# Local attention with its own bank for v and a new order on TensorE, and a feed-forward layer whose two last column blocks share one matmul

**Profile.** One profiled execution on the slowest core, in us unless ns is written; L12 is line 12 of the kernel. 1 busy time (PEld: TensorE's weight loads), 2 busy tenths in 40 slices (PEclk: granted clock), 3 DMA queues, 4 the chain that ended last, 5 costly groups with the idle time before them and its releaser, 6 DMA issues. The chain is left out here.

```text
span 3318.3 us, 60912 instructions
## 1 busy us (share of the span) xinstructions
PE 2808.3 (85%) x20072; PEld 1975.9 (60%) x20073; DVE 1713.3 (52%) x4513; ACT 1110.2 (33%) x2546; POOL 664.9 (20%) x678
## 2 busy tenths in 40 slices
PE   4877785999999379997888888699978888886998
PEld 1456675999999256665555555445545555553554
DVE  4764445111111579997666666523236666663343
ACT  1640030222222233332455555411125555552111
POOL 0000030222222023332222222111012222221121
PEclk9989975999999689998999999899989999998999
DMA  2027552555555521111211111211111111111111
GB/s 56 32 80 221 169 160 83 173 185 179 182 181 180 170 81 33 33 33 44 68 45 52 48 52 51 64 46 32 38 61 52 52 46 50 48 48 48 61 51 35
DMA packets 230562, 275.37 MB, mean 83 GB/s; under 512 B 19610, under 2 KB 205235, under 8 KB 230326
## 3 DMA queue, kind: packets, MB, share of 16 engines
q1 hardware_dynamic: 206636, 236.13, 22.5%
q10 hardware_dynamic: 16906, 18.88, 1.9%
q0 software_dynamic: 6912, 18.88, 1.8%
HBM read 233.29 MB, written 40.54 MB: 83 GB/s over the span
## 5 line engine op out<-in xcount | busy, mean ns | idle before, releaser
L271 POOL TENSOR_TENSOR win_inv_norm<-win_norm,win_minus_half 128x8 f32<-128x8 f32 x128 | 232.0, 1831 | 811.1 <-ACT win_probs L309 803.3
L309 ACT ACTIVATE win_probs<-win_masked,win_bias,win_inv_norm 128x256 f32<-128x256 f32 x512 | 302.4, 593 | 90.7 <-DVE win_bias L417 90.7
L411 DVE CUSTOM_DVE_ANT_0 win_masked<-win_ps_s,win_mask 128x256 f32<-128x256 f32 x512 | 196.4, 421 | 164.6 <-issue 96.8
L2360 PEld LDWEIGHTS expert_ps_h<-expert_xT,first_high 128*128 128x128 f32 x2304 | 270.4, 193 | 5.5 <-issue 1.9
L2360 PE MATMUL expert_ps_h<-expert_xT,first_high 128*128 128x128 f32 x2304 | 271.0, 276 | 1.3 <-DVE expert_xT L2324 0.7
L494 PE MATMUL win_ps_qk<-last_w_qkv,win_hT 128*128 128x512 f32 x512 | 260.0, 632 | 1.1 <-issue 1.1
L2379 PE MATMUL expert_ps_y<-first_low,expert_hT 128*128 x1152 | 260.4, 379 | 0.0
L2379 PEld LDWEIGHTS expert_ps_y<-first_low,expert_hT 128*128 128x128 f32 x1152 | 213.3, 190 | 26.1
L800 ACT ACTIVATE ffn_act_g<-ffn_ps_g,ffn_bias_up 128x512 f32<-128x512 f32 x96 | 65.9, 686 | 425.1 <-PE ffn_ps_a L918 425.1
L501 PE MATMUL win_ps_v<-last_w_qkv,win_hT 128*128 128x512 f32 x256 | 126.5, 617 | 81.4 <-DVE win_y L440 81.4
L928 PE MATMUL ffn_ps_y<-last_w_down,ffn_hidden 128*128 128x256 f32 (+1 forms) x768 | 190.5, 394 | 0.0
(11 more groups left out here) (262 smaller groups left out, 5084.7 us busy)
## 6 DMA issues: line engine op xcount, KB each, us to landing
first_high<-expert_up SPq DMA_DIRECT2D x72, 1024.0 KB, 5.1
first_low<-taps_by_start SPq DMA_DIRECT2D x32, 576.0 KB, 5.1
first_low<-taps_by_start ACTq DMA_DIRECT2D x32, 576.0 KB, 5.2
win_inv_wide<-inv_rows SPq DMA_DIRECT2D x128, 128.0 KB, 3.1
first_low<-expert_down SPq DMA_DIRECT2D x8, 1024.0 KB
first_low<-out_rows SPq DMA_DIRECT2D x16, 512.0 KB, 8.5
win_rot<-rotary SPq DMA_DIRECT2D x64, 128.0 KB, 2.1
inner<-win_y SPq DMA_DIRECT2D x64, 128.0 KB, 1.7
```

The lines of the kernel that those rows point to most:

```text
L271: pool.tensor_tensor(inv_norm[u][:, a, :], norm2[:, a, :], minus_half[:, :], ALU.pow)\
L309: act.activation(probs[:, p % 2, j, :], masked[:, p % 2, j, :], ACT.Exp, bias=bias[:, p, j:j + 1], scale=inv_norm[u][:, 0, h:h + 1], accum ...
L411: dve.tensor_tensor_reduce(out=masked[:, p % 2, j, :], in0=ps_s[:, j, p % 2, :], in1=mask[:, which, :, :].rearrange("p a k -> p (a k)"), s ...
L2360: mm = pe.matmul(ps_h[:, u, n, f * P:(f + 1) * P], w_up[u][:, k, cols], xT[u][:, k, :], start=(k == 0), stop=(k == KT - 1))
```

**Old kernel.**

| what | value |
|---|---|
| time, median of 3 runs (lowest to highest) | 3326.78 us (3324.0 to 3332.95) |
| the profiled execution's own time, and its span | 3320.08 us, 3318.3 us |
| TensorE matmul busy, whole span | 2808.3 us (85%) |
| VectorE, ScalarE, GpSimd busy, whole span | 52%, 33%, 20% |
| attention, 1700 to 1900 us: busy TensorE, VectorE, ScalarE, GpSimd, of 200 us | 176.63, 134.73, 104.77, 52.13 us |
| feed-forward, 2200 to 2300 us: busy TensorE, VectorE, ScalarE, of 100 us | 99.83, 29.52, 16.70 us |
| granted TensorE clock in both stretches | 1.00 of full speed |

**Computes.**

```python
h = shift_token(x)
q, k, v = jnp.split(h @ wqkv, 3, axis=-1)        # to 8 heads of 64
q = l2norm(q) * qs;  k = l2norm(k) * ksc
q, k = rotary_xpos(q, k)
# local_attention: a window of 128 queries sees its own and the previous window
sim = jnp.einsum('bhwid,bhwjd->bhwij', q * 8, look_around(k))
attn = jax.nn.softmax(jnp.where(mask, -big, sim), axis=-1)
o = jnp.einsum('bhwij,bhwjd->bhwid', attn, look_around(v))
x = x + o @ wo
# feed-forward: hidden width 682 = 5 * 128 + 42
h = shift_token(x)
h = (h - mu) / jnp.sqrt(var + 1e-05) * lg + lb
a, g = jnp.split(h @ w1 + b1, 2, axis=-1)
x = x + (a * gelu(g)) @ w2 + b2
```

**Change tried.** In attention the output projection writes to half of the values' bank (`ps_y`) instead of v's bank, so v's projection no longer waits for the residual addition two tiles back. The sums' reciprocals are transposed into q's bank and are copied out by ScalarE instead of VectorE. VectorE scales the output of the tile before between the second and third masking, and takes the reciprocals ahead of k's rotation. TensorE's list is put in another order, and its end is: v's projection, the values, k's transposes, x's transposes. In the feed-forward layer, the last 42 columns of a and of g are laid side by side (a at 0, g at 64) in one padded weight block and go through one matmul of 106 columns; the down matmul of that block runs on all 128 rows, the padding being zero. The transposes of the next group move between the two halves of the down matmuls.

```diff
+        ps_y = ps_o[:, 0:DIM // P, :].rearrange("p a b -> p (a b)")
@@ scalar
-                    act.copy(pT[:, p, :, :], ps_T[:, int(p == 1), :, :]).then_inc(pT_sb.sem, 1)
+                    act.copy(pT[:, p, :, :], ps_T[:, p % 2, :, :]).then_inc(pT_sb.sem, 1)
+                def turned_inv(t, u):
+                    wait(act, inv_ps, t)
+                    wait(act, oT_done, t - 2)
+                    act.copy(inv_turned[u][:, :], ps_qk[0:HEADS, 0, 0:P]).then_inc(inv_sb.sem, 1)
...
                     exps(t, u, 3)
-                    pT_copy(t, 2)
                     if more:
                         turned_q(t + 1)
+                    pT_copy(t, 2)
+                    turned_inv(t, u)
                     pT_copy(t, 3)
@@ vector
                     mask_pair(t, u, 1, which)
+                    if not first(t):
+                        scale_o(t - 1, 1 - u, i + u - 1)
                     mask_pair(t, u, 2, which)
                     mask_pair(t, u, 3, which)
-                    if not first(t):
-                        scale_o(t - 1, 1 - u, i + u - 1)
...
                         add_residual(t - 1, 1 - u, i + u - 1)
+                    invert_total(t, u)
                     if more:
                         rotate(t + 1, 1 - u, 1)
-                    invert_total(t, u)
-                    if more:
                         normalise_k(t + 1, 1 - u)
-                    turned_inv(t, u)
-                    if more:
                         turned_k(t + 1, 1 - u)
@@ tensor
                 def project_v(t, u):
-                    wait(pe, y_done, t - 2)
+                    wait(pe, hT_sb, t)
+                    wait(pe, v_sb, t - 1)
...
                 def values(t):
                     wait(pe, v_sb, t)
-                    wait(pe, oT_done, t - 1)
+                    wait(pe, y_done, t - 1)
...
                 def turn_inv(t, u):
                     wait(pe, inv_done, t)
-                    wait(pe, pT_sb, t, 2)
                     if not last(t):
-                        wait(pe, qT_sb, t + 1)
-                    pe.transpose(ps_T[0:HEADS, 1, 0, :], inv_total[u][:, :], ident[:, :]).then_inc(inv_ps.sem, 1)
+                        wait(pe, sin_done, t + 1, 1)
+                    pe.transpose(ps_qk[0:HEADS, 0, 0:P], inv_total[u][:, :], ident[:, :]).then_inc(inv_ps.sem, 1)
...
                     scores(t, 1)
+                    pT_pair(t, 0, more)
                     if more:
                         project(t + 1, 1 - u, 1)
-                    pT_pair(t, 0, more)
                     pT_pair(t, 1, more)
                     if not first(t):
                         project_out(t - 1)
+                    if more:
+                        turn_q(t + 1)
                     pT_pair(t, 2, more)
+                    turn_inv(t, u)
+                    pT_pair(t, 3, more)
                     if more:
                         project_v(t + 1, 1 - u)
-                        turn_q(t + 1)
-                    pT_pair(t, 3, more)
-                    turn_inv(t, u)
+                    values(t)
                     if more:
                         turn_k(t + 1)
-                    values(t)
                     if more and not before_last(t):
                         turn_x(t + 2, u, i + 1)
@@ feed-forward, tensor
-                        for a, bank in ((1, ps_g), (0, ps_a)):
+                        whole = (HT - 1) * P
+                        for cols, bank in ((whole + f * P, ps_g), (f * P, ps_a)) if f < HT - 1 else ((UP_TAIL, ps_a),):
+                            m = P if f < HT - 1 else G_AT + TAIL
                             for k in range(KT):
...
-                    if more:
-                        transposed(g + 1)
                     for b in (0, 1):
+                        if b == 1 and more:
+                            transposed(g + 1)
...
-                                               hidden[0:rows(f), f, n * P:(n + 1) * P], w_down[0:rows(f), f, :],
+                                               hidden[:, f, n * P:(n + 1) * P], w_down[:, f, :],
```

More of the change, by code:

```diff
@@ L275, in _ @@
             def _(act):
-                for q in (hT_sb, v_sb, squared, qT_sb, exp_done, pT_sb):
+                for q in (hT_sb, v_sb, squared, qT_sb, exp_done, pT_sb, inv_sb):
                     q.prime(act)
@@ L350, in _ @@
                 for q in (normed2, norm_floor, cos_done, sin_done, turned_done, k_done, kT_sb, s_masked, bias_done,
-                          inv_done, inv_sb, oT_done, y_done):
+                          inv_done, oT_done, y_done):
                     q.prime(dve)
@@ L423, in invert_total @@
                     dve.reciprocal(inv_total[u][:, :], total[u][:, :]).then_inc(inv_done.sem, 1)
[L425 to L428, removed]
                 def scale_o(t, u, pair):
@@ L439, in add_residual @@
                     dve.wait_ge(res_loaded[u], (pair + 1) * DMA)
-                    dve.tensor_tensor(y[u][:, :], ps_v[:, 0:DIM], x_res[u][:, :], ALU.add).then_inc(y_done.sem, 1)
+                    dve.tensor_tensor(y[u][:, :], ps_y, x_res[u][:, :], ALU.add).then_inc(y_done.sem, 1)
                 rotate(0, 0, 0)
@@ L483, in turn_x @@
                     pe.wait_ge(x_loaded[u], (i + 1) * 3 * DMA)
-                    wait(pe, hT_sb, t - 1)
-                    wait(pe, inv_sb, t - 2)
+                    wait(pe, qT_sb, t - 1)
+                    wait(pe, pT_sb, t - 2)
                     pe.transpose(ps_T[:, 1, 0, :], x[u][:, 0:P], ident[:, :])
@@ L492, in project @@
                     wait(pe, sin_done, t - 1, a + 1)
+                    if a == 0:
+                        wait(pe, inv_sb, t - 2)
                     for k in range(KT):
@@ L517, in turn_k @@
                     wait(pe, k_done, t)
-                    wait(pe, pT_sb, t - 1)
+                    wait(pe, pT_sb, t - 1, 3)
                     for n in range(PAIRS):
@@ L542, in pT_pair @@
                         wait(pe, hT_sb, t + 1 if more else t)
-                        wait(pe, inv_sb, t - 1)
+                    elif p == 2 or not more:
+                        wait(pe, pT_sb, t, p - 1)
                     else:
-                        wait(pe, pT_sb, t, (1, 3)[p - 2])
+                        wait(pe, qT_sb, t + 1)
                     for n in range(4):
-                        mm = pe.transpose(ps_T[:, int(p == 1), n, :], probs[:, p % 2, n // 2, (n % 2) * P:(n % 2 + 1) * P],
+                        mm = pe.transpose(ps_T[:, p % 2, n, :], probs[:, p % 2, n // 2, (n % 2) * P:(n % 2 + 1) * P],
                                           ident[:, :])
@@ L566, in turn_inv @@
                     wait(pe, inv_done, t)
-                    wait(pe, pT_sb, t, 2)
                     if not last(t):
-                        wait(pe, qT_sb, t + 1)
-                    pe.transpose(ps_T[0:HEADS, 1, 0, :], inv_total[u][:, :], ident[:, :]).then_inc(inv_ps.sem, 1)
+                        wait(pe, sin_done, t + 1, 1)
+                    pe.transpose(ps_qk[0:HEADS, 0, 0:P], inv_total[u][:, :], ident[:, :]).then_inc(inv_ps.sem, 1)
                 def project_out(t):
                     wait(pe, oT_done, t)
-                    if not last(t):
-                        wait(pe, v_sb, t + 1)
                     for n in range(PAIRS):
-                        mm = pe.matmul(ps_v[:, 0:DIM], oT[:, n, :], w_o[:, n, :], start=(n == 0), stop=(n == PAIRS - 1))
+                        mm = pe.matmul(ps_y, oT[:, n, :], w_o[:, n, :], start=(n == 0), stop=(n == PAIRS - 1))
                     mm.then_inc(y_ps.sem, 1)
@@ L623 @@
 PSUM_F32 = 512
+TAIL = HIDDEN - (HT - 1) * P
+G_AT = 64
+UP_TAIL = 2 * (HT - 1) * P
 def load_ffn_weights(queue, w_up, w_down, w1, w2, loaded):
     whole = (HT - 1) * P
-    queue.dma_start(w_up[:, :, :], w1.rearrange("(k p) n -> p k n", p=P)).then_inc(loaded, DMA)
+    rows = w1.rearrange("(k p) n -> p k n", p=P)
+    for a in (0, 1):
+        queue.dma_start(w_up[:, :, a * whole:(a + 1) * whole], rows[:, :, a * HIDDEN:a * HIDDEN + whole]).then_inc(loaded, DMA)
+        queue.dma_start(w_up[:, :, UP_TAIL + a * G_AT:UP_TAIL + a * G_AT + TAIL],
+                        rows[:, :, a * HIDDEN + whole:(a + 1) * HIDDEN]).then_inc(loaded, DMA)
     queue.dma_start(w_down[:, 0:HT - 1, :], w2[0:whole, :].rearrange("(f p) d -> p f d", p=P)).then_inc(loaded, DMA)
-    queue.dma_start(w_down[0:HIDDEN - whole, HT - 1, :], w2[whole:HIDDEN, :]).then_inc(loaded, DMA)
+    queue.dma_start(w_down[0:TAIL, HT - 1, :], w2[whole:HIDDEN, :]).then_inc(loaded, DMA)
 def gated_ffn(nc, layer, x_in, x_out, w_up, w_down, weights_in, b1, b2, ln_gain, ln_bias, ident_dram, x_block=None,
@@ L645, in gated_ffn @@
         bias_up = s.sbuf("bias_up", [P, 2, HT])
+        bias_tail = s.sbuf("bias_tail", [P, 2, HT])
         bias_down = s.sbuf("bias_down", [P, DIM])
@@ L686, in rows, with g_rows @@
             return min(P, HIDDEN - f * P)
+        def g_rows(f):
```

(42 more changed lines are left out.)

**After the run.** The changed kernel takes 3200.03 us (median of 4 runs, 3198.05 to 3206.03); the kernel before took 3325.39 us beside it (4 runs, 3319.99 to 3332.95). The profiled execution took 3198.78 us, with a span of 3197.0 us.

The account below looks back on a forecast made before the run. TensorE was taken to bound both stages; 3327 us less 55 in attention and 24 in feed-forward, plus 3 at the starts, gave 3251 us, set to 3254 us for possibly longer attention waits, range 3228 to 3285 us.

Parts of the forecast that it names:

- The down matmuls were left out of the sum: Feed-forward: no term for their row height; only an earlier start and some 0.2 us of wait at their sixth block.
- A tile of attention goes from 17.2 to 16.3 us: Attention: net gain of 0.87 us a tile, about 55 us over 64 tiles.
- Two waits go, 1.77 us: Attention, TensorE: v's projection stops waiting for the residual addition (1.36 us), the reciprocals' transpose for q's copy (0.41 us).
- Two waits come in, 0.9 us: Attention, TensorE: scores wait 0.5 us for k's copy, the early reciprocals' transpose 0.4 us for VectorE's reciprocals.
- Nothing else was to change in a tile: Attention: the other new orders fit into idle time of VectorE and ScalarE; no further term in the tile.
- One matmul group of the tail goes, 1.75 us, less a wait of 0.2 us: Feed-forward: one of two tail matmul groups goes, leaving about 1.5 us a group, 24 us over 16 groups.
- TensorE bounds both stages: TensorE busy 99.83 of 100 us in feed-forward, 176.63 of 200 us in attention; its steps and waits set the time.
- About 3 us lost at the stages' starts: Stage starts: more memsets and smaller weight loads give back some 3 us.
- The way to a slower kernel: Attention: early reciprocals' transpose and uncovered k copy each stall TensorE over 1.4 us a tile, about 3345 us; slower: 0.03.

**Why the prediction had the direction right and its range wrong.**

The forecast was 3254 us (3228 to 3285); measured were 3200.03 us. The direction was right, and the gain of 125 us is more than one and a half times the forecast one.

**What made the kernel faster.** Two stages, both set by TensorE: attention lost 68.6 us (1159.4 to 1090.8 us in both layers together), feed-forward 47.3 us (591.8 to 544.5 us). In attention the cause is the new order of the engines' lists. With that order and the output projection back in v's bank of PSUM (the old bank) attention took 1090.6 us and the kernel 3200.6 us, as fast as the whole change. With the new bank alone in the kernel before, attention took 1108.9 us: the bank brings 50.5 us where the order is the old one, and nothing where it is new. With the new order but VectorE's reciprocals back behind k's rotation the kernel took 3397.6 us, so their early place is a condition of the gain. The other moves of the order, ScalarE's copy of the reciprocals among them, were not tried one by one, and one of them costs time: with k's transposes put back ahead of the values, attention took 1073.8 us, 17 us less. In feed-forward there are two causes of about the same size: with the tails in two matmul groups again the stages took 24.5 us more (the kernel 3225.1 us), and with the tail's down matmuls on 42 rows again 21.2 us more (3221.0 us). The two make up 2.72 of the 3.03 us that a group lost; the remaining 0.3 us, some 5 us in all, was not isolated, and the new place of the next group's transposes is one candidate.

**The down matmuls were left out of the sum: the step that failed.** The change lets them run on 128 zero-padded rows instead of 42 for the last block. The prediction had no term for this, that is, it put it at nothing without a reason. But a weight load of 42 rows among loads of 128 rows has a gap of 0.33 us on either side, and a token tile's down matmuls took 2.96 us before and take 2.59 us now. Undone alone, this cost 21 us, 1.33 us in each of 16 groups. The gaps were in the trace before, in the rows of the weight loads. With 21 us more of gain the sum would be 3230 us, still 30 us above the measured time, so this step is the largest miss and not the only one.

**A tile of attention goes from 17.2 to 16.3 us: the end is right, but by luck.** Measured are 17.32 and 16.30 us, the means of two successive tiles. The 17.2 us came from one interval; the loop handles tiles in pairs, and they take 17.12 and 17.51 us. The gain is 1.02 us a tile, 65 us over 64 tiles, where 0.87 us and 55 us were forecast; the stages show 68.6 us.

**Two waits go, 1.77 us: right.** The projection of v no longer waits (1.36 us), nor does the reciprocals' transpose for the copy of q (0.41 us in one tile, 0.33 us in the other). The bank was named as what frees v; the run with the old bank shows that its later place in the list does so by itself.

**Two waits come in, 0.9 us: too small.** The reciprocals' transpose waits 0.70 us, where 0.4 us were estimated, and the scores wait 0.61 or 0.76 us for k, where 0.5 us were: 1.4 us together. By the waits alone a tile would have gained only some 0.35 us.

**Nothing else was to change in a tile: the second miss.** TensorE's steps themselves got shorter, which the sum did not have: in the first attention stage it was busy for 498.9 us before and 479.9 us after with the same number of matmuls. From the start of a step to the start of the next one, k's projection takes 1.71 us instead of 1.82 us, the output projection 1.73 us instead of 1.83 us, k's transposes 0.49 us instead of 0.58 us, and the reciprocals' transpose 0.19 us instead of 0.40 us. All four are within 0.01 us of this with the old bank, so they come with the order. The weight loads hint at why: before, those of k's projection follow the scores' loads of 64 rows behind a gap of 0.33 us, and the first of the output projection stands idle for VectorE's scaled output for 0.22 us; after, transposes stand between the scores and k's projection, and the first loads of both steps have no idle time ahead of them. That this is the cause was not isolated. So the forecast tile of 16.3 us came out because this miss and the too small waits nearly cancel.

**One matmul group of the tail goes, 1.75 us, less a wait of 0.2 us: about right.** In the run that undid it alone, it was worth 1.94 us of the up part, less a wait of 0.39 us and 0.16 us more of hand-over in the down part: 1.39 us a group against 1.5 us forecast.

**TensorE bounds both stages: right.** In feed-forward the time of a group is that of TensorE's list. In attention TensorE still idles for some 65 us of each stage, so its producers on VectorE bound it too: moving the reciprocals on VectorE alone changed the kernel by 198 us.

**About 3 us lost at the stages' starts: not seen.** Eight groups at 3.03 us less each make 24.2 us a layer, and the feed-forward stages show 23.5 and 23.8 us, so a loss there is under 1 us each. The first x load of attention came 5.3 us earlier, within the scatter of the part that runs ahead of it.

**The way to a slower kernel** was two new waits of over 1.4 us each, priced at 3345 us. By the prediction's own terms they give 2.8 - 1.77 = 1.03 us a tile, 66 us, and with -24 and +3 us 3372 us, so that price does not follow. Measured are 0.70 us and 0.61 or 0.76 us. With the reciprocals late the first grew to 2.69 us and the kernel to 3397.6 us, so the danger was real and lay in that place.

The distance from the sum of 3251 us to 3200 us is then: 23 us from feed-forward, nearly all of it the height of the down matmuls; 14 us from attention, 10 of them in the tiles (1.02 us instead of 0.87 us) and the rest at the first and last ones; 5 us of scatter ahead of attention; 3 us of start costs that were added; and some 6 us of measurement, as the kernel before took 3325 us beside the changed one and not 3327 us, and as the spans of the two profiled executions differ by 121.3 us and the medians by 125.4 us.

**What to carry to other kernels.**

Keep the height of successive weight loads the same: here a last block padded with zeros from 42 to 128 rows cost TensorE no extra time and saved the gaps on both sides, 21 us in all. Where a step on the bottleneck engine waits, try a later place for it in the list before giving it a buffer of its own. Then look which other steps the new order puts earlier, and move what they wait for forward on the other engine too: without that, TensorE's new order was slower than no change. Measure the period over a whole loop body, not over one of its tiles, and compare the steps from start to start, as the waits named in the trace made up only a third of what a tile gained (0.35 of 1.02 us).

**What the hardware showed that was not expected.**

- Row height: two weight loads of 42 rows among loads of 128 rows cost 0.37 us of TensorE time in each token tile (2.96 against 2.59 us), though each load itself is no longer (0.29 us for two, against 2.03 us for ten).
- Clock: with a wait of 2.69 us in a tile, TensorE's granted clock was 0.60 in the 3 us behind it, and 0.92 over the whole of each attention stage, where the changed kernel with waits of 0.7 us has 0.98. TensorE's busy time rose from 480 to 518 us a layer for the same matmuls. Of the 99 us that each attention stage took more, some 38 us are thus the clock and the rest the wait. By the Trainium skill, page "TensorE: Matmul & The Clock Gate", section "HAM oscillation — how this bites in real kernels", idle gaps of TensorE in every pass of a loop can lower its clock in every pass; this run agrees only in part, as the four matmuls of v's projection took 2.92 to 3.55 us behind eight of twelve such waits and 1.88 us, as at full speed, behind the other four.
- A wait costs more than its idle row says: behind the wait of 1.36 us, v's projection took 1.98 us in the kernel before. With the new bank alone, in the same place behind the same transposes and without the wait, it took 1.88 us. From the start of those transposes to the step behind v's projection it is 3.79 us with the wait and 2.15 us without, 1.64 us for an idle time of 1.36 us. Without the wait the first weight load starts 0.10 us ahead of the matmul (1708.98 against 1709.08 us), with it 0.01 us (1701.25 against 1701.26 us); I put part of the price down to that.
